# A recommender tower on one core: Gram chunks set right behind a tile's rows in the last batch, layers between them, and a later load of dense columns

**Profile.** The page is one execution under the profiler, slowest core; times in us unless marked ns, Lnnn a source line. Parts: engine busy times, 40 slices in busy tenths (PEclk is TensorE's granted clock), DMA queues, the critical chain, the costliest instruction groups (busy, mean ns, idle before and its releaser), DMA issues.

```text
span 677.2 us, 12053 instructions
## 1 busy us (share of the span) xinstructions
PE 405.8 (60%) x5340; PEld 287.8 (43%) x5340; DVE 238.2 (35%) x397; ACT 187.9 (28%) x283; POOL 266.6 (39%) x284
## 2 busy tenths in 40 slices
PE   6716756182753819456393672936549266563987
PEld 4505545161533615244272541515437152332676
DVE  7515925080642506125082430704428110100111
ACT  6405413140410504123130230403214031221652
POOL 7770733607154270624507135071531707254000
PEclk9866959586785958768596795876859678685997
DMA  8930212102031110202103021030210101011000
GB/s 225 258 86 5 76 43 53 51 20 67 20 75 32 45 54 15 76 24 60 40 17 83 18 55 44 17 82 16 67 32 9 53 8 46 22 32 36 2 2 2
DMA packets 24067, 33.34 MB, mean 49 GB/s; under 512 B 6463, under 2 KB 17473, under 8 KB 24016
## 3 DMA queue, kind: packets, MB, share of 16 engines
q0 software_dynamic: 8832, 18.11, 9.4%
q1 hardware_dynamic: 15184, 14.47, 9.1%
HBM read 32.55 MB, written 0.01 MB: 48 GB/s over the span
## 4 chain that ended last, share of the span: by engine, by line
PE 53%; issue 34%; ACT 5%; another core or an unknown queue 4%; DVE 3%; POOL 0%; DVEq 0%; POOLq 0%; ACTq 0%
PE gram L470 14%; PE prod L441 10%; PE prod L443 9%; PE back L512 5%; PE back L516 3%; PE front L415 3%; PE back L502 2%; ACT ct L626 2%; PE prod L516 1%; PE prod L512 1%; DVE ring L733 1%; ACT h L651 1%; PE back L497 1%; DVE z L753 1%
## 5 line engine op out<-in xcount | busy, mean ns | idle before, releaser
L383 POOL DMA_INDIRECT gat<-in_tbl,idx x272 | 260.7, 959 | 350.7 <-PE front L415 249.3
L470 PE MATMUL gram<-ct 128*32 128x27 f32 x4096 | 101.1, 205 | 224.2 <-issue 224.1
L470 PEld LDWEIGHTS gram<-ct 128*32 128x32 f32 x4096 | 75.5, 119 | 258.5 <-issue 257.3
L739 DVE TENSOR_SCALAR ring<-idb,rowid 125x516 fp32r<-125x516 int32 x216 | 146.6, 744 | 26.0 <-PE prod L443 25.0
L746 DVE COPY z<-gram 128x216 f32<-128x216 f32 x32 | 12.2, 383 | 365.9 <-PE gram L470 365.7
L441 PE MATMUL prod<-ring,tab_hi 125*128 125x512 f32 x272 | 124.3, 457 | 27.3 <-ACT oh L605 20.4
L443 PE MATMUL prod<-ring,tab_lo 125*128 125x512 f32 x272 | 118.6, 436 | 0.0
L633 ACT COPY z<-gram 128x216 f32<-128x216 f32 x32 | 10.9, 340 | 280.4 <-remote 211.0
L441 PEld LDWEIGHTS prod<-ring,tab_hi 125*128 125x128 f32 x272 | 59.5, 219 | 45.4 <-issue 28.2
L626 ACT COPY ct<-front 128x512 f32<-128x512 f32 (+2 forms) x80 | 72.0, 960 | 12.2 <-PE front L415 7.4
L443 PEld LDWEIGHTS prod<-ring,tab_lo 125*128 125x128 f32 x272 | 59.2, 218 | 12.4
(11 more groups left out here) (73 smaller groups left out, 223.4 us busy)
## 6 DMA issues: line engine op xcount, KB each, us to landing
idb<-in_ids_t SPq DMA_DIRECT2D x27, 258.0 KB
gat<-in_tbl,idx POOLq DMA_INDIRECT x272
oh<-in_tbl SPq DMA_DIRECT2D x3, 448.0 KB
oh<-in_dense_t SPq DMA_DIRECT2D x4, 256.0 KB
gat<-in_tbl SPq DMA_DIRECT2D x2, 448.0 KB
h<-in_tbl SPq DMA_DIRECT2D x2, 448.0 KB
w1z<-in_w SPq DMA_DIRECT2D x1, 702.0 KB
w2s<-in_w SPq DMA_DIRECT2D x1, 512.0 KB
```

What stands on the lines that cost most here:

```text
L383: nc.gpsimd.indirect_dma_start(out=gat[:, t % GS, i, :], out_offset=None, in_=tables[GATHERED[i]][:, :], in_offset=bass.IndirectOffsetOnAx ...
L470: ins = nc.tensor.matmul(gram_bank(n)[QUAD * j:QUAD * (j + 1), i, :], one, one[:, 0:NF], start=True, stop=True)
L739: nc.vector.tensor_scalar(ring[0:OH_P, k, :], idb[0:OH_P, n % IDB, :, 0:IW], rowid[0:OH_P, k:k + 1], None, ALU.is_equal).then_inc(built, 1)
```

**Timings so far.**

| what | value |
|---|---|
| time, median of 3 runs | 677.53 us (665.73 to 679.53) |
| the profiled execution's own time | 679.02 us |
| its span | 677.2 us |
| TensorE matmul busy | 405.8 us (60%) |
| VectorE busy | 238.2 us (35%) |
| ScalarE busy | 187.9 us (28%) |
| GpSimd busy | 266.6 us (39%) |
| mean granted TensorE clock | 0.756 |

**Task.**

```python
e = jnp.stack([tbl_0[ids[:, 0]], tbl_1[ids[:, 1]], ..., tbl_25[ids[:, 25]]], axis=1)
combined = jnp.concatenate([e, r_dense_x[:, None, :]], axis=1)          # 2048 x 27 x 128
interact = jnp.einsum('bfd,bgd->bfg', combined, combined)
z = interact[:, _TRIU_I, _TRIU_J]                                       # 2048 x 351
h = jnp.concatenate([z, r_dense_x], axis=1)
h = jnp.maximum(h @ W_top1 + b_top1, 0.0)                               # 479 -> 512
h = jnp.maximum(h @ W_top2 + b_top2, 0.0)                               # 512 -> 256
y = h @ W_top3                                                          # 256 -> 1
```

**Patch.** In the last batch the lists of the four tiles get another order: each tile's Gram chunks come sooner behind its transposes, and layer blocks move to between the chunks, behind them, or between the transposes. Layer block (NB, 2, 1) of tile 14 moves from the end into the list of tile 15. In the first tile of batches 1 and 2 (u == 0) the layer block J[0] moves from ahead of the last transpose to behind the one-hot product O[1]. The load of the next batch's dense columns also waits until the Gram phase of the batch's second tile is done.

```diff
--- before.py
+++ after.py
@@ -104,17 +104,18 @@
         return (S[0:4] + A[0:1] + S[4:5] + A[1:2] + S[5:6] + T[0:1] + A[2:3] + S[6:7] + T[1:2] + A[3:4] + S[7:8]
                 + T[2:3] + A[4:5] + T[3:4] + A[5:6] + T[4:5] + A[6:8] + [("P", 0)] + O[0:1] + G[0:1] + PL + G[1:2] + O[1:2] + G[2:4])
     if t == TILES - 1:
-        return T[0:1] + N[4:5] + T[1:2] + N[5:6] + T[2:3] + Z + T[3:4] + N[6:7] + E[0:3] + T[4:5] + E[3:4] + G + E[4:5]
+        return T[0:2] + Z + E[0:2] + T[2:3] + E[2:5] + T[3:5] + E[5:6] + G
+
 
 
     if last and u == 0:
-        return T[0:4] + Z + T[4:5] + J[0:2] + G[0:1] + PL + G[1:2] + J[2:3] + G[2:4]
+        return T[0:4] + Z + T[4:5] + J[0:1] + G[0:1] + PL + G[1:2] + J[1:2] + G[2:4] + J[2:4]
     if last and u == 1:
-        return T[0:2] + J[3:4] + T[2:3] + Z + T[3:5] + J[4:5] + G[0:1] + PL + G[1:2] + J[5:6] + G[2:4]
+        return T[0:2] + Z + T[2:3] + J[4:5] + T[3:5] + G[0:1] + PL + G[1:2] + J[5:6] + G[2:4] + J[6:7]
     if last:
-        return T[0:2] + J[6:7] + T[2:3] + Z + T[3:5] + N[0:2] + G[0:1] + PL + G[1:2] + N[2:4] + G[2:4]
+        return T[0:2] + Z + N[0:2] + T[2:3] + N[2:4] + T[3:5] + N[4:5] + G[0:1] + PL + G[1:2] + N[5:6] + G[2:4] + N[6:7]
     if u == 0:
-        return T[0:2] + O[0:1] + T[2:3] + Z + T[3:4] + J[0:1] + T[4:5] + O[1:2] + G[0:1] + PL + G[1:2] + J[1:2] + G[2:4]
+        return T[0:2] + O[0:1] + T[2:3] + Z + T[3:5] + O[1:2] + J[0:1] + G[0:1] + PL + G[1:2] + J[1:2] + G[2:4]
     if u == 1 and b == 0:
         return T[0:2] + O[2:3] + T[2:3] + Z + T[3:5] + halves(3, 0) + G[0:1] + PL + G[1:2] + halves(3, 1) + G[2:4]
     if u == 1:
@@ -137,7 +138,7 @@
 
 
 
-END = [("Z", TILES - 1), ("L", NB, 2, 1), ("L", NB, 3, 0)]
+END = [("Z", TILES - 1), ("L", NB, 3, 0)]
 TAIL = [("L", 1, m) for m in range(M1)] + [("L", 2, m) for m in range(M2)] + [("L", 3, 0)]
 
 
@@ -356,7 +357,9 @@
                         load_idb(order_of(b + 1, m) + IDB)
                     if m == 2 and 2 <= b + 1 < NB:
 
+
                         sp.wait_ge(back_done, BACK_INDEX[("L", b - 1, 1, M1 - 1)] + 1)
+                        sp.wait_ge(gram_done, GC * (BT * b + 2))
                         sp.wait_ge(placed, BT * b)
                         load_dense(b + 1)
                 if b > 0:
@@ -560,11 +563,10 @@
                     pe.wait_ge(gram_dve, GC // 2 * (TILES - 1) + 1)
                 dense_part(tail_banks[m], TAIL_JOB, m)
             turn_pairs(TILES - 1)
-            layer_step(*END[1][1:])
             pe.wait_ge(back_free, BACK_INDEX[("Z", TILES - 1)] + 1)
             for m in range(M1):
                 layer_block(tail_banks[m], TAIL_JOB, 1, m).then_inc(tail_done, 1)
-            layer_step(*END[2][1:])
+            layer_step(*END[1][1:])
             _, lo, hi = TAIL_JOB
             for k in range(M1):
 
@@ -705,10 +707,9 @@
                     elif kind == "L":
                         finish_step(*q)
             copy_pairs(TILES - 1)
-            finish_step(*END[1][1:])
             for i, (_, n, m) in enumerate(TAIL):
                 if i == M1:
-                    finish_step(*END[2][1:])
+                    finish_step(*END[1][1:])
                 act.wait_ge(tail_done, i + 1)
                 finish_block(tail_banks[i], TAIL_JOB, len(JOBS), n, m, tail_free)
```

**Effect.** Run time went up by 1.6%.

The changed kernel took 683.87 us (median of 10 runs, 679.63 to 687.75) against 675.10 us of the kernel before in the same comparison. The ratio is 1.016, with a 95% interval of 1.011 to 1.022: slower, though not clear of 2%. The ratio compares the fast runs alone (runs over 1.5% above the fastest of their kernel are left out), so it is larger than the quotient of the medians, and the profiled execution of the kernel before, 679.02 us, is one of those left out. The profiled execution took 686.21 us, its span is 684.4 us, 7.2 us more than the span before.

A forecast was written before the change was run, and what follows sets the result against it. A tile's time was set by when its last row transpose releases the gathers two tiles on, plus the work left after the gathers. -8 +7 -6 +3 = -4 gave 673.5 us; predicted 673 us, range 660 to 684.

The forecast's parts named there:

- -8: Tiles 4 and 8: one layer block moves from ahead of the last transpose to behind it, 8 us saved over both.
- +7: Tile 13: two layer blocks that ran inside gathers now stand ahead of its last transpose, delaying the last gathers 7 us.
- -6: Tile 13: early Gram chunks mostly get through before starving, so the 6.26 us block falls inside the gathers, saving 6 us.
- +3: Tiles 14, 15: layers wait for unready pairs, and the block that hid pair picking moves ahead of the Gram; 3 us.
- put at 0: Dense load: it moves away from the gathers, with an effect of 0 us.
- The forecast's own way to the slow side: Tile 13's first chunks starve anyway, its block stays behind the gathers, tiles 4 and 8 give only 3 us: 684.5 us.

**Why the prediction was wrong.**

The forecast was 673 us, a gain of 4 us made up of -8 in the first tiles of batches 1 and 2, +7 and -6 in tiles 12 and 13, and +3 in tiles 14 and 15 and the tail. The kernel became 1.6% slower (ratio 1.011 to 1.022), 9 us by the medians and 11 by the ratio. **The main cause is the new order of tiles 14, 15 and the tail**: with that order put back alone the ratio fell to 1.001. The second cause, in the trace as large, is tiles 12 and 13, where an expected refund did not come: with their order put back alone the ratio fell to 1.008. **The step of the forecast that failed is that refund, -6**; next to it the +3 was too small by more than half.

- **The first tiles of batches 1 and 2: right.** A layer block of 3.5 us taken from ahead of a tile's last transpose lets the next gathers begin sooner, and inside the gathers the block is free. That order alone made the kernel some 7 us faster (674.56 us, ratio 0.990), and its trace shows 3.4 and 3.7 us at the two places, against the 8 us forecast. The later load of the dense columns was put at 0; the gain came without it, and over the stretch that holds the load the traces with it (404.2, 404.3, 404.3 and 406.1 us) show no gain over the trace without it (404.4 us).
- **Layer blocks ahead of tile 13's last transposes, +7: right.** From the gathers released by tile 12 to those released by tile 13 it took 46.50 us, 38.39 before: 8.1 us later. With the lists of tiles 12 and 13 put back it was 38.4 us again.
- **The early Gram chunks of tile 13, -6: this step failed.** The Gram chunks are the small matmuls of the row products. The forecast was that chunks begun right behind the transposes would get most of their matmuls through before the gathers starve them, so that the 6 us layer block behind them would fall inside the gathers. Of the 128 records of the first two chunks 62 came at once, where it had been 45; they were through 0.8 us after the chunks' start, 1.3 us after the first gather, and then the stall began. The rest dribbled out, and the layer block started 24.2 us after the first gather, against 24.7 before. When the starved chunks get through goes with the gathers' end and not with their own start: over five Gram phases of three kernels the chunks began 0.6 to 8.7 us after the first gather, and two chunks were done 24.2 to 25.0 us after it each time. So +7 and -6 came out as 8.1 and -0.5 in the trace, and even the 0.5 was gone at the next tile's transposes (32.3 us after the first gather, 32.2 before, with a block of 0.62 us moved ahead of them). With the 6 us block put ahead of the chunks, inside the gathers, those transposes began 28.4 us after the first gather, but the time showed no gain (ratio 1.021, 1.013 to 1.030). Two kernels that differ by tiles 12 and 13 and the dense load lay 7.7 us apart (682.25 and 674.56 us).
- **Tiles 14, 15 and the tail, +3: the waits were right, the size was not.** The waits came as forecast: TensorE stood 1.65, 1.66 and 2.05 us for pairs that VectorE was still picking. But the sum had no term for the clock of the layer blocks behind them. The granted clock was 0.92, 0.91 and 0.78 over the three stretches behind tile 13, where it had been 1.00, 0.98 and 0.79; the 0.79 lay on blocks that filled the wait for pairs, the 0.78 on layer 1 behind the unfilled wait. The last layer 1 took 2.93 and 2.56 us instead of 1.52 and 1.50. From the first transposes of tile 14 to the end the trace went from 46.7 to 54.2 us; two kernels that differ by this order and the dense load lay 11.8 us apart (686.36 and 674.56 us). With the three waits filled by matmuls whose results nobody reads, the clock was 1.00 throughout and the 54.2 us became 48.75: 5.5 us came back with the clock, against 7.5 us lost. That is at most what the order had cost through the clock, as the kernel before also had half-clock blocks in its last stretch; 2 us or more are left to the waits and the order.

In the trace the parts close: a lead of 8.5 us up to tile 12, 8.2 us lost by the first transposes of tile 14 and 7.5 us behind them make the 7.2 us by which the span grew. By run times on one chip they make -7 + 7.7 + 11.8 = +12.5 us, 1.8% of 682.69 us, with the later load counted twice; the whole change, on another chip, made 1.1 to 2.2%.

The forecast's own way to the slow side gave 684.5 us, close to the 683.87 measured. It had the starved chunks right, but the nearness is in part luck: it gave the first tiles 3 us, where they gave 7 to 8, and the tail 3 us, where it cost 7.5, and the two misses nearly cancel.

TensorE's clock followed its idleness here: the last stretch ran at 0.78 with 2.05 us of waiting left open in it and at 1.00 with that wait filled. The rule is told in the Trainium skill, "TensorE: Matmul & The Clock Gate", section "What's actually happening": the throttled state is the default, and activity releases it. The trace agrees.

The gathers' hold on the Gram chunks shows as "issue", time in which TensorE waited for nothing that the profile records. Why the matmuls come slowly while the gathers run was not tried and stays open. In the stall of tile 13, from 602 to 622 us, the profile's instruction queue moved no packet; it moved one between 597 and 602 us and one between 622 and 625. The Trainium skill, "Runtime: NRT & Kernel Launch", section "Instruction fetch mechanics", tells that an engine's instructions are fetched over a DMA queue of its own in blocks of 16 KiB, at a cost mostly hidden. The block size agrees with the profile's instruction queue (0.69 MB in 42 packets, 16.4 KB each). A row of slow packets is thus not what drew the stall out; whether a fetch was held up before its packet began, no run here shows.

**What to carry to other kernels.**

When a layer block is moved, ask what stood still while it ran: a block that fills a wait for another engine is nearly free, and here it also kept TensorE's clock up for what followed, so moving it away cost the wait and the slower matmuls behind it. If work is held up until a background transfer ends, starting that work earlier does not end it earlier; start the transfer sooner, as the new order of the first tiles did, or move other work from behind the transfer's end into it, which here shortened the trace at that place by 3.9 us but not measurably the time.

**What was not expected of the hardware.**

- Twenty matmuls of no use (forty records) made a kernel faster: the ratio went from 1.016 to 1.004, through a granted clock of 1.00 in place of 0.92, 0.91 and 0.78 in the last three stretches.
- A run of small matmuls begun 0.6 us after the first gather is held up as fully as one begun later: 62 records at once, and the last of 128 at 622.2 us, 23.7 us after the first, where two full chunks without gathers take 1.31 us.
